# A graph-attention kernel: SyncE's move table in bytes, deeper rings for q rows and location rows, and one wait less on GpSimd

### Which function is being tuned?

```python
q = (h @ Wq).reshape(n, H, DK)
k = (h @ Wk).reshape(n, H, DK)
v = (h @ Wv).reshape(n, H, DK)
e = jnp.einsum('ehd,ehd->eh', k[src], q[dst]) / np.sqrt(DK).astype(np.float32)
m = jax.ops.segment_max(e, dst, num_segments=n)
ex = jnp.exp(e - m[dst])
z = jax.ops.segment_sum(ex, dst, num_segments=n)
attn = ex / z[dst]
a = jax.ops.segment_sum(attn[:, :, None] * v[src], dst, num_segments=n)
o = a.reshape(n, DM) @ Wo
x = _layernorm(h + o, ln1_g, ln1_b)
f = jax.nn.relu(x @ W1 + b1) @ W2 + b2
y = _layernorm(x + f, ln2_g, ln2_b)
return _layernorm(h + y)      # h is the kernel's input x
```

### What was edited?

The ring of q rows `qr` grows from 4 slots to 8, and a block's rows are fetched 7 steps ahead (`AHEAD`) instead of 3; the accumulators `R` stay at 4 slots (`RSLOTS`), so that there are now two tables of slots. The ring of location rows grows from 2 to 4 (`LOCS`). The tables `moves`, `qslots` and `rslots` hold bytes; SyncE loads the 24 values of four iterations at once, where it loaded twice 3 values of 32 bits in each; a finished block's entries are put LAG + 1 rows later in the table for that. In GpSimd's loop the wait for `s_oht`, VectorE's turned one-hot of the same double step, is gone. Not shown: `blk_row` and b2's row now lie in the first stage's scratch space, and the index of `s_rst` is counted with `RSLOTS`.

```diff
@@ -24,10 +24,13 @@
 LAG = G + 5
 LEAD = 4
 OH = 4
-SLOTS = 4
+SLOTS, RSLOTS = 8, 4
+LOCS = 4
+ROUND = 4
 AHEAD = SLOTS - 1
 PARTS = 3
 LANES, UNITS = 10, 6
...
@@ -66,11 +69,11 @@
             if eng is nc.gpsimd and not isinstance(n, int):
                 eng.nop(nofuse=True)
 
-    def load8(eng, regs, table, at):
+    def load8(eng, regs, table, at, top):
 
         n = min(8, STEPS - at)
         eng.load(regs[:n], table[0:1, at:at + n])
-        return [eng.snap(r, min_val=0, max_val=SLOTS - 1) for r in regs[:n]]
+        return [eng.snap(r, min_val=0, max_val=top) for r in regs[:n]]
 
     def dram(name, shape, dt):
         return nc.dram_tensor(name, shape, dt, kind="Internal").ap()
...
-        R = sb("R", [P, SLOTS, W])
+        R = sb("R", [P, RSLOTS, W])
         qr = sb("qr", [P, SLOTS, PARTS, D], bf16)
         ring = sb("ring", [P, LANES, UNITS, W])
         oh = sb("oh", [P, OH, 2, P], bf16)
-        locb = sb("locb", [P, 2, 4 * P], bf16)
+        locb = sb("locb", [P, LOCS, 4 * P], bf16)
         oht = sb("oht", [P, 2, 2, P])
         loc_t = sb("loc_t", [P, 2 * STEPS], bf16)
         keep_t = sb("keep_t", [P, STEPS])
-        blk_row = sb("blk_row", [1, TROWS], i32)
-        slots = sb("slots", [1, STEPS], i32)
-        moves = sb("moves", [1, STEPS, 6], i32)
+        qslots = sb("qslots", [1, STEPS], u8)
+        rslots = sb("rslots", [1, STEPS], u8)
+        moves = sb("moves", [1, TURNS, 6], u8)
         wo = sb("wo", [P, KC, D])
         w1 = sb("w1", [P, KC, DFF])
         w2 = sb("w2", [P, FC, D])
-        gain = sb("gain", [P, 5, D])
+        gain = sb("gain", [P, 4, D])
         idx = sb("idx", [P, 3, J], i32)
         masks = sb("masks", [P, 2, RT], bf16)
         Xe = sb("Xe", [P, P + 1])
...
@@ -198,8 +203,8 @@
                 sp.dma_start(idx[:, b % 3], src_d[:, b * J:(b + 1) * J]).then_inc(s_idx[b % 3], 16)
 
         def load_loc(sp, c):
-            sp.dma_start(locb[:, c % 2], loc_d[c * 4 * P:(c + 1) * 4 * P].rearrange("(a w) -> a w", a=1)
-                         .to_broadcast([P, 4 * P])).then_inc(s_loc[c % 2], 16)
+            sp.dma_start(locb[:, c % LOCS], loc_d[c * 4 * P:(c + 1) * 4 * P].rearrange("(a w) -> a w", a=1)
+                         .to_broadcast([P, 4 * P])).then_inc(s_loc[c % LOCS], 16)
 
         def load_masks(sp, b):
             for h in range(HEADS):
...
@@ -265,11 +270,12 @@
                         sp.wait_ge(s_srcst, 16)
                         for b in range(3):
                             load_idx(sp, b)
+                        for c in range(LOCS):
+                            load_loc(sp, c)
                         for b in range(2):
-                            load_loc(sp, b)
                             load_masks(sp, b)
-                        sp.wait_ge(s_qst[0], 32)
-                        sp.wait_ge(s_qst[1], 16)
+                        for i in range(2):
+                            sp.wait_ge(s_qst[i], 16 * ((AHEAD + 1 - i) // 2))
                         sp.dma_start(qr[:, 0:AHEAD], q_d[0:AHEAD].rearrange("b p k n -> p b k n")).then_inc(s_q0, 16)
                 sp.wait_ge(s_tld, 32)
                 sp.wait_ge(s_cols, 48)
...
@@ -469,13 +476,18 @@
                     split(t)
                 dve.wait_ge(s_tld, 32)
                 brow, same = row_f[0:1, 0:TROWS], row_f[0:1, TROWS:2 * TROWS - 1]
-                link(dve, v.tensor_copy(brow, blk_row[:]))
+                qslot, rslot = (row_f[0:1, n * TROWS:(n + 1) * TROWS].bitcast(i32) for n in (3, 4))
+                link(dve, v.tensor_copy(brow, blk_row))
                 link(dve, v.tensor_tensor(same, brow[:, 1:TROWS], brow[:, 0:TROWS - 1], ALU.is_equal))
-                v.tensor_single_scalar(slots[:], blk_row[:, 0:STEPS], SLOTS - 1, ALU.bitwise_and)
-                for n, (at, change) in enumerate(((AHEAD, AHEAD - 1), (0, 0))):
-                    v.tensor_scalar_min(moves[:, :, 3 * n], brow[:, at:at + STEPS], float(BLOCKS - 1))
-                    v.tensor_single_scalar(moves[:, :, 3 * n + 1], blk_row[:, at:at + STEPS], SLOTS - 1, ALU.bitwise_and)
-                    v.tensor_scalar(moves[:, :, 3 * n + 2], same[:, change:change + STEPS], -1.0, 1.0,
+                v.tensor_single_scalar(qslot, blk_row, SLOTS - 1, ALU.bitwise_and)
+                link(dve, v.tensor_single_scalar(rslot, blk_row, RSLOTS - 1, ALU.bitwise_and))
+                v.tensor_copy(qslots[:], qslot[:, 0:STEPS])
+                v.tensor_copy(rslots[:], rslot[:, 0:STEPS])
+                for n, (at, change, late_by, table) in enumerate(((AHEAD, AHEAD - 1, 0, qslot), (0, 0, LAG + 1, rslot))):
+                    to = moves[:, late_by:late_by + STEPS]
+                    v.tensor_scalar_min(to[:, :, 3 * n], brow[:, at:at + STEPS], float(BLOCKS - 1))
+                    v.tensor_copy(to[:, :, 3 * n + 1], table[:, at:at + STEPS])
+                    v.tensor_scalar(to[:, :, 3 * n + 2], same[:, change:change + STEPS], -1.0, 1.0,
                                     ALU.mult, ALU.add).then_inc(s_moves, 1)
                 dve.wait_ge(s_moves, 2)
                 for t in range(TURN + 3, BLOCKS):
...
@@ -525,19 +537,20 @@
 
             @block.sync
             def _(sp):
-                regs = [sp.alloc_register(f"sp_move{n}") for n in range(6)]
+                regs = [sp.alloc_register(f"sp_move{n}") for n in range(6 * ROUND)]
                 tops = (BLOCKS - 1, SLOTS - 1, 1)
                 for it in range(STEPS + LAG + 2):
-                    s, r = it, it - LAG - 1
+                    s, r, at = it, it - LAG - 1, it % ROUND * 6
+                    if it % ROUND == 0:
+                        sp.load(regs, moves[0:1, it:it + ROUND].rearrange("a r n -> a (r n)"))
                     if s < STEPS:
-                        sp.load(regs[0:3], moves[0:1, s, 0:3])
-                        blk, slot, new = (sp.snap(x, min_val=0, max_val=top) for x, top in zip(regs[0:3], tops))
+                        blk, slot, new = (sp.snap(x, min_val=0, max_val=top) for x, top in zip(regs[at:at + 3], tops))
                         wait(sp, s_qx, s)
                         sp.dma_start(qr[:, ds(slot, 1)].rearrange("p a k n -> p (a k) n"), q_d[ds(blk, 1)].rearrange("b p k n -> (b p) k n"),
                                      cond=new).then_inc(s_q[s % SLOTS], 16)
-                    if it % 2 == 0 and it // 2 + 2 < STEPS // 2:
-                        c = it // 2 + 2
-                        wait(sp, s_oh, 2 * (c - 1))
+                    if it % 2 == 0 and it // 2 + LOCS < STEPS // 2:
+                        c = it // 2 + LOCS
+                        wait(sp, s_oh, 2 * (c - LOCS + 1))
                         load_loc(sp, c)
                     b = it // G
                     if it % G == 1 and b >= 1 and b + 2 < BATCHES:
@@ -549,14 +562,14 @@
                         wait(sp, s_cin, b - 1)
                         load_masks(sp, b)
                     if r >= 0 and r < STEPS:
-                        sp.load(regs[3:6], moves[0:1, r, 3:6])
-                        blk, slot, done = (sp.snap(x, min_val=0, max_val=top) for x, top in zip(regs[3:6], tops))
+                        blk, slot, done = (sp.snap(x, min_val=0, max_val=top) for x, top in zip(regs[at + 3:at + 6], (BLOCKS - 1, RSLOTS - 1, 1)))
                         wait(sp, s_acc, r + 1)
                         sp.dma_start(a_d[ds(blk, 1)].rearrange("b p w -> (b p) w"), R[:, ds(slot, 1)].rearrange("p a w -> p (a w)"),
-                                     cond=done).then_inc(s_rst[r % SLOTS], 16)
+                                     cond=done).then_inc(s_rst[r % RSLOTS], 16)
                 for n in range(SLOTS):
                     sp.wait_ge(s_q[n], 16 * (STEPS // SLOTS))
-                    sp.wait_ge(s_rst[n], 16 * (STEPS // SLOTS))
+                for n in range(RSLOTS):
+                    sp.wait_ge(s_rst[n], 16 * (STEPS // RSLOTS))
 
             @block.gpsimd
             def _(pool):
@@ -588,7 +601,6 @@
                     if u >= 0:
                         j = 2 * u % J
                         wait(pool, s_wts, u // G + 1)
-                        wait(pool, s_oht, u + 1)
                         vp = v_at(u)[:, :, W_DVE:W_DVE + W_POOL, :]
                         wp = wts[:, u // G % 2, :].rearrange("p (h j) -> p j h", h=HEADS)[:, j:j + 2, W_DVE:W_DVE + W_POOL]
                         nc.gpsimd.tensor_tensor(vp, vp, wp.unsqueeze(3).to_broadcast([P, 2, W_POOL, DZ]), ALU.mult).then_inc(s_wp, 1)
...
@@ -605,7 +617,7 @@
 
                 def expand(s):
                     if s % 8 == 0:
-                        slot[:] = load8(pe, regs, slots, s)
+                        slot[:] = load8(pe, regs, qslots, s, SLOTS - 1)
                     wait(pe, s_oh, s + 1)
                     wait(pe, s_mul, s - 1)
                     if s >= AHEAD:
...
@@ -803,9 +815,9 @@
 
                 def onehot(s):
                     c = s // 2
-                    wait(dve, s_loc[c % 2], 16 * (c // 2 + 1))
```

(27 more changed lines are left out.)

### Where does the old version spend its time?

How to read it: one execution, slowest core, us unless ns; L and a number is a source line. 1 busy time by engine, 2 the same in 40 slices (tenths; PEclk the granted TensorE clock), 3 DMA queues, 4 the chain that set the end, 5 groups by cost and what they waited for, 6 DMA issues and landing times. The chain is left out here.

```text
span 2740.8 us, 52316 instructions
## 1 busy us (share of the span) xinstructions
PE 2458.4 (90%) x9682; PEld 1438.2 (52%) x9682; DVE 2130.5 (78%) x4316; ACT 1845.7 (67%) x10551; POOL 1710.5 (62%) x1651
## 2 busy tenths in 40 slices
PE   8999999788898898889888998889889986999997
PEld 3444444345555555555555555555555554555554
DVE  5114222399999899889989998999989984999997
ACT  1111111288998899789988998899989983544443
POOL 3001000288888788778878887888878862566665
PEclk9999999999999999999999999999999999999999
DMA  4444332498898898788878888888889861344442
GB/s 172 163 104 168 120 118 115 172 316 280 285 294 277 271 298 285 247 267 278 289 253 279 290 289 272 275 285 286 292 263 294 288 226 54 120 127 123 123 129 89
DMA packets 250169, 608.21 MB, mean 222 GB/s; under 512 B 56179, under 2 KB 92147, under 8 KB 249758
## 3 DMA queue, kind: packets, MB, share of 16 engines
q0 software_dynamic: 130960, 435.20, 46.6%
q1 hardware_dynamic: 117774, 167.97, 20.5%
q10 hardware_dynamic: 1152, 2.10, 0.2%
HBM read 735.92 MB, written 176.96 MB: 333 GB/s over the span
## 5 line engine op out<-in xcount | busy, mean ns | idle before, releaser
L573 POOL DMA_INDIRECT ring<-kv_tab,idx x880 | 911.2, 1035 | 213.8 <-issue 165.0
L665 PE MATMUL ps_a<-ring,oht 128*128 128x260 f32 x3520 | 884.3, 395 | 104.5 <-DVE R L802 71.8
L713 ACT ACTIVATE ring<-ring 128x64 f32<-128x64 f32 x3520 | 844.6, 242 | 129.6 <-DVE ring L736 123.4
L665 PEld LDWEIGHTS ps_a<-ring,oht 128*128 128x128 f32 x3520 | 652.3, 193 | 348.3 <-issue 255.8
L615 PE MATMUL ps_qx<-qr,oh 128*128 x2640 | 664.8, 389 | 132.7 <-DMA qr<-q_d 87.5
L688 ACT ACTIVATE ring<-ring,wts 128x65 f32<-128x65 f32 x2640 | 673.7, 335 | 0.0
L713 ACT ACTIVATION_READ_ACCUMULATOR ring<-ring 128x1 f32 x3520 | 660.2, 188 | 0.0
L736 DVE TENSOR_TENSOR ring<-ps_qx,ring 128x1024 f32<-128x1024 f32 x440 | 533.2, 1212 | 56.0 <-PE ps_qx L615 41.8
L594 POOL TENSOR_TENSOR ring<-ring,wts 128x520 f32<-128x520 f32 x440 | 471.1, 1071 | 143.0 <-DVE oht L729 114.0
L615 PEld LDWEIGHTS ps_qx<-qr,oh 128*128 128x128 bf16 x2640 | 257.9, 101 | 410.6 <-issue 187.8
L802 DVE SCALAR_TENSOR_TENSOR R<-R,keep_t,ps_a 128x520 f32 x440 | 328.8, 747 | 81.3 <-issue 38.0
(11 more groups left out here) (150 smaller groups left out, 2428.0 us busy)
## 6 DMA issues: line engine op xcount, KB each, us to landing
qr<-q_d SPq DMA_DIRECT2D x440, 384.0 KB
a_d<-R SPq DMA_DIRECT2D x440, 260.0 KB
locb<-loc_d SPq DMA_DIRECT2D x220, 128.0 KB
kv_tab<-ring SPq DMA_DIRECT2D x49, 516.0 KB, 2.7
ring<-in_x SPq DMA_DIRECT2D x98, 256.0 KB, 2.7
q_d<-ring POOLq DMA_DIRECT2D x49, 384.0 KB, 2.6
ring<-kv_tab,idx POOLq DMA_INDIRECT x880
ring<-a_d SPq DMA_DIRECT2D x49, 260.0 KB, 3.5
```

Source lines behind the costliest of these rows:

```text
L573: pool.indirect_dma_start(out=row_at(n), out_offset=None, in_=kv_tab, in_offset=bass.IndirectOffsetOnAxis(ap=idx[:, b % 3, n % J:n % J + 1 ...
L665: ins = nc.tensor.matmul(ps_a[:, n, 0:W // 2], oht[:, u % 2, i, :], vv[:, i, 4 * n:4 * n + 4, :].rearrange("p h d -> p (h d)"), start=(i = ...
L713: ins = nc.scalar.activation(prod, prod, ACT.Copy, accum_out=est[:, s // G % 2, h, j + i:j + i + 1])
```

### What were the times without the change?

| what | before |
|---|---|
| time, median of 3 (lowest to highest) | 2737.42 us (2735.39 to 2749.3) |
| profiled execution: its own time, its span | 2742.63 us, 2740.8 us |
| busy: PE, PEld, DVE, ACT, POOL | 90%, 52%, 78%, 67%, 62% |
| DVE, in tenths of 40 slices of 68.5 us | `5114222399999899889989998999989984999997` |
| DMA engines, the same | `4444332498898898788878888888889861344442` |
| products of the double steps (line 736): in all, and from 900 to 2200 us | 440, 330 |

### What was predicted before the run?

No engine was taken as full; SyncE's late fetches coupled them in the 440 double steps. VectorE's removable waits, 73 us in 330 steps, made some 97 us in 440; less a sixth, 80 us: 2657 us, range 2605 to 2715.

### Did it help?

Run time went up by 2.4%.

| | before | after |
|---|---|---|
| time, median of 4 | 2743.36 us | 2807.47 us (2793.99 to 2829.57) |
| ratio to before, 95% interval | | 1.0243 [1.0158, 1.0328] |
| span of the profiled execution | 2740.8 us | 2792.2 us |

What follows compares the result with a forecast made beforehand.

Steps and rivals of the forecast that it cites:

- SyncE runs late, and VectorE waits for q rows and location rows; these waits would go: In the 440 double steps, most of VectorE's waits for expanded q (31.1 us) and location rows (31.7 us) would go.
- less a sixth: Of the summed gain, some 97 us, a sixth would return in other waits, with GpSimd, TensorE and DMA nearly as full.
- One load instead of eight frees SyncE: In SyncE's nearly always working queue, one load of 24 bytes replaces eight register loads in four steps; no separate size given.
- GpSimd's wait for the one-hot is lost time, and 10 us of VectorE's time hang on it: GpSimd's 65.8 us behind the one-hot are partly in series with VectorE through the scatter product; 10 us of VectorE's time counted.
- The way to the other side: Loads costing in proportion to registers stop VectorE's and TensorE's queues: 2 us in each of 55 batches, about 2780 us; slower 0.05.

### Why was the prediction wrong?

The prediction was 2657 us, from shorter waits of VectorE; the kernel took 2807 us. The main cause is the wait that the change took out of GpSimd's loop. With it, GpSimd's multiplication of the v rows always began after VectorE's turned one-hot of the same double step and ran beside VectorE's product and block sum, which take a tensor from PSUM, and the reduction. Without it, the multiplication runs much of the time beside VectorE's weighing of the v rows, scans, masked maximum and bf16 one-hot, and these stand still until it is over: the mean weighing went from 0.28 to 0.43 us, the masked maximum from 0.33 to 1.13 us. The changed kernel with this single wait put back took 2658.6 us (0.9688 of before, [0.9672, 0.9704]); the kernel before with this single wait taken out took 2873.7 us (1.0457 [1.0433, 1.0481]).

The Trainium skill, "SBUF — State Buffer", SBUF: two separate sides, states the mechanism: the port pair that VectorE and GpSimd share is "an exclusive lock, not a bandwidth split", taken for a whole instruction, and on VectorE's side only an operation in a two-port mode, or one with two inputs in SBUF against a GpSimd operation that reads SBUF, asks for it. The traces agree for seven kinds of operation of VectorE beside GpSimd's multiplication: the weighing, the scan and the masked maximum, with two inputs in SBUF, and the fast bf16 one-hot took 0.96 to 1.87 us on average where they take 0.28 to 0.43 us otherwise; the reduction, the block sum and the product kept 0.68, 0.75 and 1.21 us. The same section gives the pair to whichever starts first. With the multiplication waiting only for VectorE's weighing (2678.3 us), 59 turned one-hots that began 0.2 to 0.4 us ahead of it kept their time, which agrees; in the changed kernel 24 bf16 one-hots whose records open 0.6 to 0.7 us ahead of the multiplication's stood still all the same, which does not, as far as GpSimd's rough records go.

Step by step:

- *SyncE runs late, and VectorE waits for q rows and location rows; these waits would go.* That was right, and the kernel with only GpSimd's wait put back shows it: VectorE's waits for location rows and the expanded q, 31.7 and 31.1 us in 1300, are gone there, and its idle time fell from 0.36 to 0.17 us in a double step. In that kernel the rest of the change brought 86 us (2744.5 to 2658.6). The forecast for this part, without the removed wait, comes to about 70 us (62.8 us by 440/330, less a sixth), so that the 2658.6 us lie so near the 2657 us by some luck. The ring of location rows went from four double steps to eight, and not from two to four as the prediction had it: each of its rows serves two. Which part of the change brings the 86 us, no run tells apart.
- *One load instead of eight frees SyncE.* The sum took this as won, and it was not. The load of 24 bytes took 5.0 us and eight loads of three 32-bit values 5.4 us, so that four steps save some 0.3 us. The bytes make a load dear: VectorE's load of eight slots went from 0.60 to 1.83 us when nothing about it but the type of its table changed. SyncE waited for the block sum 62.8 us of 1300 before and 80.0 us with only the GpSimd wait put back; it is still nearly always at work. That leaves the deeper rings, which let q rows and location rows be late without anybody waiting, as the likelier source of the 86 us; that is argued and not run.
- *GpSimd's wait for the one-hot is lost time, and 10 us of VectorE's time hang on it.* This step failed, in sign and in size. Of the 65.8 us that GpSimd waited, in 38 of 330 steps, some 21 us passed while VectorE made the two one-hots that the wait is for; the prediction counted only what the wait cost. The wait also kept the multiplication off VectorE's operations with two tensors in SBUF and off the bf16 one-hot. Taking it out costs 149 us with the deeper rings and 129 us without them.
- *The way to the other side* was sought in register loads that cost in proportion to their registers, 2 us in each of 55 batches. From bytes they do (0.23 us a register for eight, 0.21 us for 24), and the loads grew, VectorE's by 1.23 us and TensorE's by 1.33 us a batch, but little of it shows: VectorE's new idle time ahead of the rescale, with GpSimd's wait put back, is 15.9 us in 43 batches. The price was mis-summed as well: 55 times 2 us on 2737 us, with little won, is about 2850 us and not 2780. What made the kernel slower was not among the prediction's rivals.

The durations of before spoke of none of this, because the wait kept nearly all collisions out of them: only 6 of 329 weighings lay beside a multiplication, with 0.34 us on average and up to 0.47 us against 0.28 us. Those six were the hint, and each ended 0.16 us behind the multiplication.

### What carries over to other kernels?

A wait of an engine off the critical path can be a timetable: before one is taken out as superfluous, look at what the released operation will run beside; here it was a GpSimd multiplication beside VectorE's operations with two tensors in SBUF or its fast bf16 ones. If the same operations of a saturated engine grow longer after a change, list their durations by what the other engine did meanwhile; that shows the collision and its price in one table. A register load is to be costed from a trace with the type of its table: eight registers took 0.60 us from 32-bit values and 1.83 us from bytes, so that putting many values in one load won next to nothing here. A load of 24 registers from 32-bit values was not run.

### What did the hardware show that was not expected?

- An operation can stand still for longer than the multiplication (1.07 us). In the changed kernel this is a masked maximum, 0.33 us by itself, whose record opens 0.62 us ahead of the multiplication's, with GpSimd still at a gather (the lines of both engines, start us and us):

```profile
1147.36 1.84 DVE L788 SCALAR_TENSOR_TENSOR Tm<-masks,cs,Gm 128x128 f32<-128x128 bf16 x1
```

```profile
1146.88 1.08 POOL L586 DMA_INDIRECT ring<-kv_tab,idx  x1 [0.31 <-issue]
1147.98 1.07 POOL L606 TENSOR_TENSOR ring<-ring,wts 128x520 f32<-128x520 f32 x1
```

  It ends 0.15 us after the multiplication. The bf16 one-hot does the same (24 times 1.86 to 1.95 us, against 0.39 us by itself). When a multiplication waiting behind a gather starts to hold VectorE up can't be read from these records, since GpSimd's spans are rough; it stays open.
- The same instructions settle into two rhythms within one execution, 4.31 and 3.70 us for a double step, for hundreds of microseconds each. What tips the kernel from one into the other was not found; it may be why its times spread over 36 us where those of the changed kernel with GpSimd's wait put back spread over 4 us.
